# A graph network on one core: layer-0 duplicates merged within a tile, scatters in sets of 14, no separate setup program, layer 1 weighed in its round

### Which function is being tuned?

```python
h = jnp.maximum(_layernorm(x), 0.0)
messages = h[src] + relu(edge_attr @ We + be)
agg = segment_sum(messages, dst, num_segments=100000)
z = (1.0 + epsilon) * h + agg
z = relu(_batchnorm(z @ W1 + b1, g1, beta1))
x = x + relu(_batchnorm(z @ W2 + b2, g2, beta2))
h = jnp.maximum(_layernorm(x), 0.0)
deg = segment_sum(ones, row, num_segments=100000)
msgs = (rsqrt(deg)[row] * rsqrt(deg)[col])[:, None] * h[col]
out = x + segment_sum(msgs, row, num_segments=100000) @ W.T + b
```

### What does the change do?

A group now holds 7 tiles, and each tile is compared only with itself: 7 blocks to a group in place of 15. Destinations that two neighbouring tiles share are no longer merged; the adds go out in sets of 14 tiles, the even ones first and then the odd ones, each tile position with a semaphore of its own. An odd tile waits for its two even neighbours to land. A computed row of values (`hold`) makes the adds of a set go one by one where tiles further apart share a destination. Ten groups of 7 are merged inside the normalisation (12 of 5 before), and three sets of 14 (eight groups of 5 before) are scattered there. The setup program is gone: its work stands at the heads of the main program's engine programs. In layer 1 the weighing of round k moves from round k+1 into round k, and TensorE takes over from SyncE the last waits for stored blocks.

```diff
-    G1, G2 = 5, 8
-    SPARE_ROWS = 2 * G1
+    G1, G2 = 7, 8
+    WT = 2 * G1
+    SPARE_ROWS = WT
-    EARLY, PLACED, FIRST_AT, SPACING = 8, 12, 10, 3
-    CHUNKS = 3
+    EARLY, PLACED, FIRST_AT, SPACING = 3, 10, 10, 3
+    CHUNKS = 2
...
+        EVENS = [WT - 2] + list(range(0, WT - 2, 2))
+        ODDS = [WT - 1] + list(range(1, WT - 1, 2))
...
-            if others:
-                if g > 2:
-                    pool.wait_ge(before, pool.value_load(hold[0:1, g - 1:g], min_val=16 * G1, max_val=16 * G1 * NS))
-                elif g:
-                    pool.wait_ge(before, landed)
-                pool.sem_inc(pool_go, 1)
-                for t in others:
-                    add(t)
-            if g:
-                pool.wait_ge(before, landed)
-                pool.sem_inc(s_landed, 1)
-            add(first)
+            preceding = pool.value_load(hold[0:1, w:w + 1], min_val=16, max_val=through(NWIN))
+            for n, j in enumerate(EVENS):
+                if w:
+                    pool.wait_ge(s_sent[j], through(w - 1))
+                if w and j == 0:
+                    pool.wait_ge(s_sent[WT - 1], through(w - 1))
+                if n:
+                    pool.wait_ge(s_sent[EVENS[n - 1]], preceding)
+                    pool.sem_inc(pool_go, 1)
+                add(j)
+            if w:
+                for j in ODDS:
+                    pool.wait_ge(s_sent[j], through(w - 1))
+                pool.sem_inc(s_landed, 1)
+            for n, j in enumerate(ODDS):
+                pool.wait_ge(s_sent[j - 1], through(w))
+                if j + 1 < WT:
+                    pool.wait_ge(s_sent[j + 1], through(w))
+                pool.wait_ge(s_sent[ODDS[n - 1] if n else EVENS[-1]], preceding)
                 pool.sem_inc(pool_go, 1)
+                add(j)
...
-                dve.scalar_tensor_tensor(out=pairs(same[g % len(same)], j, 0, j + 1), in0=keyT[g % 2][:, 0:(j + 1) * P],
-                                         scalar=flat(dst_k)[:, t:t + 1], in1=upto[:, (ORDER - 2 - j) * P:(ORDER - 1) * P],
+                dve.scalar_tensor_tensor(out=block_of(same[g % len(same)], j), in0=keyT[g % 2][:, j * P:(j + 1) * P],
+                                         scalar=flat(dst_k)[:, t:t + 1], in1=upto,
...
-            for o in range(n):
-                for j in range(o, n):
-                    t = g * G1 + j
-                    m = nc.tensor.matmul(tot[:, o * D:(o + 1) * D], pairs(same[g % len(same)], j, o, o + 1),
-                                         flat(msgs)[:, t * D:(t + 1) * D], start=(j == o), stop=(j == n - 1))
+            for j in range(n):
+                t = g * G1 + j
+                m = nc.tensor.matmul(tot[:, j * D:(j + 1) * D], block_of(same[g % len(same)], j),
+                                     flat(msgs)[:, t * D:(t + 1) * D], start=True, stop=True)
...
-            with ExitStack() as scope:
...
-                with nc.Block() as block:
...
+                    sync_setup(sp)
+                    load(0)
+                    for h in range(2):
+                        load_big(sp, 0, 1, h)
+                    sync_empty(sp)
...
-                    if k:
-                        weigh(k - 1)
                     if k + 2 < NL:
                         stats(k + 2)
-                    if k == 1:
-                        compare(1)
-                    if k and k + 1 < NL:
+                    weigh(k)
+                    if k + 1 < NL:
                         compare(k + 1)
-                weigh(NL - 1)
...
+                    if k == 1:
+                        keep(0)
...
+                pe.wait_ge(p3_landed, TOLD)
+                for k in range(TOLD, NB):
+                    pe.wait_ge(n_out[k % B], stored_by(k))
+                    pe.sem_inc(p3_landed, 1)
```

More of the change, by code:

```diff
@@ L168, in preln_gin_then_gcn @@
         need = sb("need", [1, NG], i32)
[L169 removed]
+        hold = sb("hold", [1, NWIN], i32); hold_all = sb("hold_all", [1, NWIN], i32); held = sb("held", [1, NWIN])
         big = sb("big", [P, max(NG * J * D + 3 * HALVES * QW, NKEPT * BN)])
@@ L201, in compared, with through, scatter, add @@
             return min(G1 * (g + 1), LIVE)
-        def scatter(pool, g):
-            def add(t):
+        EVENS = [WT - 2] + list(range(0, WT - 2, 2))
+        ODDS = [WT - 1] + list(range(1, WT - 1, 2))
+        def through(w):
+            return 16 * (w + 2)
+        def scatter(pool, w):
+            def add(j):
+                t = w * WT + j
                 pool.indirect_dma_start(
                     out=table[:, :], out_offset=bass.IndirectOffsetOnAxis(ap=dest[:, t:t + 1], axis=0),
[L208 to L213, removed]
-            if others:
-                if g > 2:
-                    pool.wait_ge(before, pool.value_load(hold[0:1, g - 1:g], min_val=16 * G1, max_val=16 * G1 * NS))
-                elif g:
-                    pool.wait_ge(before, landed)
-                pool.sem_inc(pool_go, 1)
-                for t in others:
-                    add(t)
-            if g:
-                pool.wait_ge(before, landed)
-                pool.sem_inc(s_landed, 1)
-            add(first)
@@ new lines, in preln_gin_then_gcn @@
+            params = sem("params"); weights = sem("weights"); indices = sem("indices"); dst_indices = sem("dst_indices")
+            cleared = sem("cleared"); const = sem("const"); zeroed = sem("zeroed"); marks = sem("marks")
+            turned = sem("turned"); placed = sem("placed"); sized = sem("sized"); emptied = sem("emptied"); wl_turned = sem("wl_turned")
+            MARKS = 2 + 2 + 5
+            N_PARAMS = 2 * J + 1
+            N_WEIGHTS = 3 + 1 + 7
+            SETUP = XR - 2
+            assert SETUP in LAST and XR - 1 in LAST
@@ new lines, in preln_gin_then_gcn, with setup_only @@
+            zeros = aside[LAST.index(XR - 1)][:, 0:(ROWS - N) // P * D]
+            N_EMPTIED = 1 + -(-beyond.shape[1] // zeros.shape[1])
+            used_aside = [0]
+            def setup_only(n, dt=f32):
+                lo = used_aside[0]
+                used_aside[0] = lo + n
+                assert used_aside[0] <= wide
+                t = aside[LAST.index(SETUP)][:, lo:lo + n]
+                return t if dt == f32 else t.bitcast(dt)
+            wl, epst, eps1 = setup_only(D), setup_only(1), setup_only(2)
@@ new lines, in preln_gin_then_gcn, with sync_setup @@
+            trash_i, iota_i, number_i = setup_only(SPARE_ROWS, i32), setup_only(QW, i32), setup_only(1, i32)
+            ends_i, held_i = setup_only(NB, i32), setup_only(NWIN, i32)[0:1, :]
+            def sync_setup(sp):
+                sp.dma_start(flat(src_i), src_tiles[:, :]).then_inc(indices, 16)
+                for h in range(2):
+                    load_big(sp, 0, 0, h)
+                sp.dma_start(flat(dst_i), dst_tiles[:, :]).then_inc(dst_indices, 16)
+                sp.wait_ge(cleared, 1)
+                for j in range(J):
+                    sp.dma_start(WeB[DE * j:DE * (j + 1), D * j:D * (j + 1)], We[:, :]).then_inc(params, 16)
+                    sp.dma_start(beB[0:1, D * j:D * (j + 1)], be.rearrange("(a d) -> a d", a=1)).then_inc(params, 16)
@@ new lines, in sync_empty, with scalar_setup @@
+            def sync_empty(sp):
+                sp.wait_ge(zeroed, 1)
+                sp.dma_start(table[N + WT * P:ROWS, :].rearrange("(p r) d -> p (r d)", p=P), zeros[:, 0:(ROWS - N - WT * P) // P * D]).then_inc(emptied, 16)
+                for lo in range(0, beyond.shape[1], zeros.shape[1]):
+                    n = min(zeros.shape[1], beyond.shape[1] - lo)
+                    sp.dma_start(beyond[:, lo:lo + n], zeros[:, 0:n]).then_inc(emptied, 16)
+            def scalar_setup(act):
+                act.dma_start(epst, epsilon.rearrange("(a d) -> a d", a=1).broadcast_to((P, 1))).then_inc(params, 16)
+                for w, t in ((W1, w1[:, :]), (W2, w2[:, :]), (Wl, wl)):
+                    act.dma_start(t, w[:, :]).then_inc(weights, 16)
+                act.dma_start(blB[:, :], bl.rearrange("(a d) -> a d", a=1).broadcast_to((P, D))).then_inc(weights, 16)
+                for n, v in enumerate((b1, g1, beta1, b2, g2, beta2, bl)):
+                    act.dma_start(cols[:, n:n + 1], v.rearrange("(p a) -> p a", a=1)).then_inc(weights, 16)
+                act.wait_ge(const, 4)
@@ new lines, in clear_slots, with vector_setup @@
+            def clear_slots(pool):
+                for j in range(WT):
+                    pool.dma_start(table[N + j * P:N + (j + 1) * P, :], zeros[:, 0:D]).then_inc(s_sent[j], 16)
+            def vector_setup(dve):
+                dve.memset(zeros, 0.0).then_inc(zeroed, 1)
+                dve.memset(order[:, :], 1.0).then_inc(zeroed, 1)
+                dve.memset(folds[:, :, 0:1], float(B * BN))
+                dve.memset(weight[:, 0:1], 1.0)
+                dve.memset(weight[:, 1:2], float(B * BN))
+                dve.memset(gain[:, :], 1.0).then_inc(sized, 1)
+                dve.memset(sign[:, 1:2], 1.0).then_inc(sized, 1)
```

(72 more changed lines are left out.)

324 lines of the change are left out of this document (146 added, 178 removed).

### Where does the old version spend its time?

The page is one execution under the profiler, slowest core; times in us unless marked ns, Lnnn a source line. Parts: engine busy times, 40 slices in busy tenths (PEclk is TensorE's granted clock), DMA queues, the critical chain, the costliest instruction groups (busy, mean ns, idle before and its releaser), DMA issues.

```text
span 1815.6 us, 25715 instructions
## 1 busy us (share of the span) xinstructions
PE 1348.4 (74%) x6474; PEld 845.5 (47%) x6474; DVE 1290.5 (71%) x4725; ACT 1165.4 (64%) x2008; POOL 1213.9 (67%) x1005
## 2 busy tenths in 40 slices
PE   2745565649999999997999988777777676767760
PEld 0123333326678555554444444344334566666660
DVE  5999999977676645454777755454545999999960
ACT  3999999998964767775777666555555344444430
POOL 6666666656888887677675005657673588888887
PEclk9986666659999999999999999999999799999995
DMA  6999999974557999987866499999999466556553
GB/s 217 366 353 344 340 345 338 310 217 72 71 93 190 348 347 350 325 317 284 238 208 202 154 409 403 396 407 404 404 404 383 128 89 93 93 91 94 88 68 33
DMA packets 198072, 454.49 MB, mean 250 GB/s; under 512 B 45040, under 2 KB 96896, under 8 KB 191700
## 3 DMA queue, kind: packets, MB, share of 16 engines
q1 hardware_dynamic: 120670, 399.87, 60.3%
q0 software_dynamic: 75264, 52.35, 19.9%
q10 hardware_dynamic: 2016, 0.92, 0.2%
HBM read 285.58 MB, written 167.44 MB: 250 GB/s over the span
## 4 chain that ended last, share of the span: by engine, by line
DMA 24%; DVE 17%; PE 15%; POOL 9%; issue 6%; ACT 3%; SPq 1%; POOLq 0%; ACTq 0%; DVEq 0%
DMA work<-y_feature_major 10%; PE psum L1138 9%; DMA out_dram<-big 6%; POOL out_dram L206 6%; DMA rows<-out_dram 4%; DMA out_dram<-big,places 3%; PE psum L1028 2%; DVE work L1358 2%; DVE m_st L1311 2%; POOL out_dram L1277 2%; DVE rows L1358 2%; DVE work L1307 2%; DVE work L1345 2%; DVE rows L1345 2%; PE psum L985 2%
## 5 line engine op out<-in xcount | busy, mean ns | idle before, releaser
L206 POOL DMA_INDIRECT out_dram<-big,places x196 | 317.9, 1622 | 111.7 <-issue 81.0
L1265 POOL DMA_INDIRECT big<-out_dram,dst_i x196 | 200.3, 1022 | 240.0 <-issue 210.1
L1277 POOL DMA_INDIRECT out_dram<-big,places x196 | 311.6, 1590 | 72.4 <-issue 51.3
L1454 PE MATMUL psum<-work,w 128*128 128x512 f32 x392 | 200.8, 637 | 90.3 <-ACT work L1398 90.1
L507 POOL DMA_INDIRECT big<-in_x_dram,src_i x196 | 192.4, 982 | 99.2 <-issue 65.0
L732 POOL DMA_INDIRECT norm<-inv_sqrt_degree,src_i x196 | 185.1, 945 | 70.9 <-issue 64.8
L1286 DVE TENSOR_SCALAR work<-work,cols 128x1024 f32<-128x1024 f32 x98 | 74.7, 762 | 183.7 <-ACT work L1406 183.6
L1028 PE MATMUL psum<-work,w 128*128 128x512 f32 x392 | 184.4, 593 | 0.2 <-ACT work L1079 0.2
L1398 ACT ACTIVATE work<-work,bn_t,bn_s 128x1024 f32<-128x1024 f32 x66 | 81.8, 1240 | 152.5 <-DMA work<-y_feature_major 149.4
L1138 PE MATMUL psum<-work,w 128*128 128x512 f32 x392 | 170.7, 598 | 8.2 <-ACT work L1128 8.2
L620 ACT ACTIVATE big<-big,n_nm,n_rs 128x128 f32<-128x128 f32 x400 | 156.3, 484 | 0.0
(11 more groups left out here) (194 smaller groups left out, 3100.7 us busy)
## 6 DMA issues: line engine op xcount, KB each, us to landing
work<-y_feature_major SPq DMA_DIRECT2D x132, 512.0 KB, 6.6
rows<-out_dram SPq DMA_DIRECT2D x98, 512.0 KB, 6.2
rows<-in_x_dram SPq DMA_DIRECT2D x98, 512.0 KB, 12.0
out_dram<-big SPq DMA_DIRECT2D x73, 528.0 KB, 14.1
y_feature_major<-work SPq DMA_DIRECT2D x66, 512.0 KB, 5.2
big<-in_x_dram SPq DMA_DIRECT2D x50, 512.0 KB, 7.6
n_x<-in_x_dram SPq DMA_DIRECT2D x48, 512.0 KB, 7.7
out_dram<-big SPq DMA_DIRECT2D x24, 1024.0 KB, 5.8
```

The source lines that it names most:

```text
L206: pool.indirect_dma_start(out=table[:, :], out_offset=bass.IndirectOffsetOnAxis(ap=dest[:, t:t + 1], axis=0), in_=flat(msgs)[:, t * D:(t + ...
L1265: pool.indirect_dma_start(out=edge_rows[:, g * J + j, :], out_offset=None, in_=out[:, :], in_offset=bass.IndirectOffsetOnAxis(ap=dst_i[:, ...
L1277: pool.indirect_dma_start(out=out[:, :], out_offset=bass.IndirectOffsetOnAxis(ap=dest[:, n:n + 1], axis=0), in_=edge_rows[:, n, :], in_off ...
L1454: m = nc.tensor.matmul(psum[u % 2][:, h * BANK:(h + 1) * BANK], w2[:, :], feats[u % 2][:, h * BANK:(h + 1) * BANK], start=True, stop=True)
```

### How long did it take before?

| what | value |
|---|---|
| time, median of 3 runs | 1816.06 us (1816.0 to 1817.5) |
| the profiled execution's own time | 1817.33 us |
| its span | 1815.6 us |
| mean granted TensorE clock | 0.916 |
| TensorE busy | 1348.4 us, 74% |
| VectorE busy | 1290.5 us, 71% |
| ScalarE busy | 1165.4 us, 64% |
| GpSimd busy | 1213.9 us, 67% |

### What was predicted before the run?

The prediction took TensorE to bound the stretch before the first pass, VectorE and DMA the normalisation, and GpSimd layer 1's adds. Savings of 37 + 12 + 8 = 57 us gave about 1760 us, range 1735 to 1795.

### Did it help?

New time over old: 0.9753, so faster.

The changed kernel takes 1772.3 us (median of 4 runs, 1766.2 to 1774.78) against 1816.03 us (4 runs): a ratio of 0.9753, 95% interval 0.9732 to 0.9775, or 43.7 us less. The profiled execution took 1774.51 us with a span of 1772.7 us.

A forecast was written before the change was run, and what follows sets the result against it.

The forecast's parts named there:

- TensorE bounds the stretch, ScalarE is next, so 37 us go: Between normalisation and first pass: some 60 us of TensorE merging go, ScalarE's 114.72 us is next, stretch 160 to about 123 us.
- the first pass keeps its pace: First pass: starts at about 525 us, keeps its pace with TensorE busy 261.67 of 275 us, ends near 800.
- the scatter must not hold it back, and the even-odd waits are free: Layer 0's scatter beside the first pass: 154 adds at about 2 us end near 710 us; waits look back about 9 us.
- The rival in which every add waits for the one before it: Scatter: needless hold values, 154 adds at 5 us each, ending about 1200 us; kernel about 2150 us; chance of slower 0.04.
- 12 us from the setup program: Kernel start: dropping the setup program fills the stretch at 20 to 40 us, where traffic was 0.48, saving about 12 us.
- smaller comparisons bring little: Normalisation: VectorE is busy 312.26 of 320 us, but DMA engines stand at 0.99 too, so smaller comparisons gain little.
- 8 us from weighing earlier in layer 1: Layer 1's adds: GpSimd bounds the stage; of 21 us idle that is not issue, weighing earlier recovers about 8 us.

The follow-up runs named there:

- both kinds of work put back: Kernel after, with each merging matmul behind the normalisation issued three times and each comparison there made twice: 1801.08 us, ratio 0.9899 to the kernel before.

### Why was the prediction nearly right, and where it was not?

Forecast were 1760 us with a range of 1735 to 1795; measured were 1772.3 us. The sign, the range and the place of the gain were right. Of the four terms the main one was near, partly by luck, and the other three were off.

**What caused the gain.** The stretch between the normalisation and the first pass fell from 174.6 to 133.6 us, 41.0 us of the 43.7. The main cause is that TensorE has less merging to do, 7 matmuls for 7 tiles where it had 15 for 5: the busy time of these matmuls fell from 94.9 to 35.3 us, and issuing each of them three times in the kernel after brought 28.2 us of the stretch back, with a time of 1800.3 us. The cut gave its full worth only together with a second part of the change, which neither its description nor the prediction weighed: the degree counts run beside the merging for 14 of its 18 rounds, where it was 14 of 28.

**The step "TensorE bounds the stretch, ScalarE is next, so 37 us go".** The first half was right: TensorE was busy 165.06 of 174.6 us, and 48.90 of the last 50.40. The size was near, 41.0 us, but in part by luck: the step took the matmuls as the whole cause and left out when the work falls. With the matmuls cut alone in the kernel before, the stretch lost only 12.7 us (1807.4 us, with the kernel before at 1819.8 beside it): half of the merging rounds came after the last degree count, and there VectorE's comparisons set the pace while TensorE waited 17.6 us for them. With the counts spread over 20 of the 28 rounds as well, which by itself took 5.6 us off the stretch in one trace, the two together took 27.3 us off (1791.6 us). The busy share of VectorE over the whole stretch, 116.75 of 160 us, hid that it was the next limit in the part that mattered. The other 13.7 us belong to groups of 7, comparisons of one block and ten tiles fewer to merge in the stretch; these were not taken apart. Doubling the comparisons in the kernel after cost only 4.8 us, since with spread counts most run beneath the step functions.

ScalarE is indeed busy nearly throughout the 116.5 us of its step functions afterwards, but it is not alone in front: TensorE is busy 119.65 us of the stretch and ScalarE 119.98. Some 60 us of merging matmuls went as forecast (59.6), yet TensorE's busy time fell by 45.4 only, for that of the count matmuls rose from 71.5 to 86.7 us, with the same number of them and the same mean duration (339 and 338 ns). Why was not looked into.

**The step "the first pass keeps its pace".** The first pass took 280.2 us in place of 273.3, and 6.9 us of the gain went back. The pace itself was kept, the beginning was lost: behind the first 20 us a block took 2.78 us before and 2.80 after. In its first 20 us the pass issued 20 of its 392 matmuls of 128x512 where the kernel before issued 28, which is two blocks of 98, about 5.6 us by that pace (an estimate). TensorE had stood idle for 4.65 us ahead of it, waiting for the first block, and its granted clock was 0.50 from 530 to 535 us. The loads came late because they wait until TensorE has transposed the finished counts; with the counts spread, that falls into the last merging round. This is a cost of the spreading that helped the stretch. In the kernel after with every late comparison issued twice, putting the counts back to three groups a round shortened the pass from 278.2 to 274.1 us while it lengthened the stretch by 8.0.

The adds do slow the pass: with layer 0's later adds left out it took 270.0 us, TensorE at 38.4 to 39.1 of 40 us where it is at 36.2 to 36.6 beside them. But they were beside it for 151 us in the kernel before as well, and the kernel before with matmuls cut and counts spread, beside them for 177 us, took 274.7. The prediction counted this cost in neither kernel, and it nearly cancels. The attribution of the 6.9 us rests on one trace of each kernel.

**The step "the scatter must not hold it back, and the even-odd waits are free".** This was right. The last add started at 703.5 us, forecast about 710, adds went out at 1.55 us and 0.30 us to the next, and the issue of the pass's loads waited 0.3 us in all for landed adds (0.7 us in the kernel before). The margin was not without limit: with two drains in each set of 14 these waits came to 61.2 us, the pass ended 55 us later and the kernel took 1835.1 us. The rival in which every add waits for the one before it did not come about.

The add's 1.55 us on GpSimd is not its transfer. The Trainium skill, in "Perfetto Trace Analysis", section "DMA Instruction — SWDGE (GPSIMD)", states that the profiled end of such an instruction is the end of descriptor generation and not of the movement. The traces agree: an add took 1552 ns on the engine and a median of 7.2 us to land in the kernel after, and a landing is what a drain waits for (7.70 us idle at one of them).

That duplicates within a tile still have to be merged, while those of neighbouring tiles, which go out in separate adds, need not be, is in line with the Trainium skill, "DMA: Bandwidth & Descriptors", section "Rules for kernel authors": indices must be unique within one indirect scatter, and duplicates are to be summed ahead. No run here left the duplicates of a tile unmerged.

**The step "12 us from the setup program".** The first step function of the counts, the mark that ends the normalisation, starts 6.6 us earlier. Traffic from 20 to 40 us rose from 154 to 238 GB/s, and that is where the traces differ: from 40 us on both kernels move 341 to 342 GB/s at a DMA share of 0.98 to 0.99. The term was mis-sized by a factor of two. That smaller comparisons bring little there agrees with this, though no run tried them alone.

**The step "8 us from weighing earlier in layer 1".** The 196 adds took 375.4 us from the first to the last, 376.9 before, and the first came 23.0 us behind the last matmul of layer 0, 23.3 before: under 2 us in all. GpSimd was the bound, as said; at 1566 + 300 ns the 195 steps alone are 363.9 us, an estimate by which 13.0 us were to be had at most, and 1.5 were. The idle time ahead of the adds that the prediction aimed at, what is not issue, did fall by 8.5 us (from 21.1 to 12.6), but issue rose by 6.9 (from 51.3 to 58.2) and took most of it back.

The sum thus came to 6.6 + 41.0 - 6.9 + 0.6 + 1.5 = 42.8 us in the traces, where 57 were forecast.

### What carries over to other kernels?

Find the limit of a stretch part by part, not by its average. When the busiest engine's work is cut, look at the part where nothing else runs that could hide the next engine's work: that is where the next limit shows. Spreading work over the rounds is worth little while one engine is full throughout (5.6 us here), and a good deal once it is not (14.6 us). But ask what the spread work's end releases: a step that waits for it moves to the end too, and here it delayed the loads of the next stage. And when work runs beside a stage both before and after a change, only the difference counts.

### What did the runs show of the hardware?

The granted clock fell where TensorE was no limit. From 100 to 350 us, where the DMA engines are at 0.98 to 1.00, it was 0.69 on the mean before, TensorE busy 140.27 of 250 us with 450 matmuls, and 0.56 after, with 269 matmuls and 152.92 us busy. From 300 to 385 us it stood at 0.50 in the kernel after, which is the lower of the two levels (1.2 GHz). The same matmuls took longer (the bias product's median went from 692 to 1056 ns), and the normalisation still ended earlier. The change also brought a gap of 4.65 us of TensorE ahead of the first pass, and its first products ran at up to 1057 ns against 592. With both kinds of work put back the gap was 5.2 us and the clock 0.67 from 560 to 565 us, but it was back at 1.00 from 565 us on and every product took 592 to 595 ns.
